# Attention scores on four 64x64 tiles of the array, in place of two of 64x128

### What does this kernel compute?

```python
q = (x @ Wq).reshape(Bx, Tx, N_HEAD, HEAD_DIM).transpose(0, 2, 1, 3)
k = (x @ Wk).reshape(Bx, Tx, N_KV, HEAD_DIM).transpose(0, 2, 1, 3)
v = (x @ Wv).reshape(Bx, Tx, N_KV, HEAD_DIM).transpose(0, 2, 1, 3)
q, k = _rope(q, k)
qg = q.reshape(Bx, N_KV, REPEATS, Tx, HEAD_DIM)
scores = jnp.einsum('bgrtd,bgsd->bgrts', qg, k) * scale
i = jnp.arange(Tx)[:, None]
j = jnp.arange(Tx)[None, :]
allowed = (j <= i) & (i - j < WINDOW)
scores = jnp.where(allowed, scores, -jnp.inf)
attn = jax.nn.softmax(scores.astype(jnp.float32), axis=-1).astype(q.dtype)
out = jnp.einsum('bgrts,bgsd->bgrtd', attn, v)
```

### What was edited?

For i > 0 the 128 queries are handled as two halves of 64, each in three or two matmuls with 64 stationary columns: half 0 meets keys of blocks 2i-2, 2i-1 (128 keys, written to the second and fourth 64 columns of the score tile) and 2i (64 keys, third); half 1 meets blocks 2i-1, 2i, 2i+1 (192 keys, second to fourth). For i = 0, half 0 meets 64 keys and half 1 meets 128. The output partitions select the half of the array's columns, the input partitions the half of its rows. The first 64 columns of a score tile are no longer written. The predicated copy reads one 64-column block, broadcast to both halves, under a mask that is cleared for half 0 in the last 64 columns.

```diff
--- before.py
+++ after.py
@@ -145,6 +145,7 @@
         sin_sb = sb("sin_sb", [P, T])
         ident = sb("ident", [P, P])
         later_key = sb("later_key", [P, REP, P], i8)
+        diagonal_key = sb("diagonal_key", [P, REP, P], i8)
         masked = sb("masked", [P, 1])
         su_in_sb = sb("su_in_sb", [P, CT])
         su_mid_sb = sb("su_mid_sb", [P, FT])
@@ -359,6 +360,11 @@
             nc.gpsimd.affine_select(out=later_key[:, :, :], in_=later_key[:, :, :], compare_op=ALU.is_gt,
                                     fill=0.0, base=0, pattern=[[0, REP], [1, P]],
                                     channel_multiplier=-1).then_inc(const_done, 1)
+
+            pool.wait_ge(const_done, 3)
+            nc.gpsimd.tensor_copy(diagonal_key[:, :, :], later_key[:, :, :]).then_inc(const_done, 1)
+            pool.wait_ge(const_done, 4)
+            nc.gpsimd.memset(diagonal_key[0:P // 2, :, P // 2:P], 0).then_inc(const_done, 1)
 
             def rotate(row, kind, n):
 
@@ -681,8 +687,15 @@
 
                     wait_apart(dve, "dve", s_ready, b * STEPS + n + 1)
                     own = s_heads(n, 1)
-                    earlier = s_heads(n, 0) if n % TT else masked[:, :].rearrange("p (a k) -> p a k", a=1).to_broadcast([P, REP, P])
-                    nc.vector.copy_predicated(own, later_key[:, :, :], earlier).then_inc(s_folded, 1)
+                    if n % TT:
+                        diagonal = S[:, n % 2, :, :, P // 2:P].rearrange("p b h (o k) -> p (b h) o k", o=1
+                                                                         ).to_broadcast([P, REP, 2, P // 2])
+                        nc.vector.copy_predicated(own.rearrange("p r (a k) -> p r a k", a=2),
+                                                  diagonal_key[:, :, :].rearrange("p r (a k) -> p r a k", a=2), diagonal
+                                                  ).then_inc(s_folded, 1)
+                    else:
+                        nothing = masked[:, :].rearrange("p (a k) -> p a k", a=1).to_broadcast([P, REP, P])
+                        nc.vector.copy_predicated(own, later_key[:, :, :], nothing).then_inc(s_folded, 1)
                     dve.wait_ge(s_folded, b * STEPS + n + 1)
                     nc.vector.tensor_reduce(negmax[:, n % 2, :], own, axis=AX.X, op=ALU.max, negate=True
                                             ).then_inc(max_done, 1)
@@ -850,14 +863,22 @@
                     if n >= 2:
 
                         pe.wait_ge(exp_done, b * STEPS + n - 1)
-                    k0, k1 = max(i - 1, 0) * P, (i + 1) * P
+                    HP = P // 2
+
+                    pieces = [(0, 2 * HP, 2 * i, 1), (1, 2 * HP, 2 * i, 2)]
+                    if i:
+                        pieces = [(0, HP, 2 * i - 2, 2), (1, HP, 2 * i - 1, 3), (0, 2 * HP, 2 * i, 1)]
                     for slot in range(2):
-                        for half in range(2):
-
-                            dst = S[:, n % 2, half, slot, 2 * P - (k1 - k0):2 * P]
-                            rows = slice(half * D, (half + 1) * D)
-                            last = nc.tensor.matmul(dst, q_stack[rows, g % 2, slot, i * P:(i + 1) * P],
-                                                    k_stack[rows, g % 2, k0:k1], start=True, stop=True)
+                        for a, col, block, blocks in pieces:
+                            for half in range(2):
+                                rows = slice(half * D, (half + 1) * D)
+                                dst = S[a * HP:(a + 1) * HP, n % 2, half, slot, :].rearrange("p (c k) -> p c k", c=4)
+                                at = col // HP
+                                step = 2 if blocks == 2 and a == 0 else 1
+                                last = nc.tensor.matmul(dst[:, at:at + (blocks - 1) * step + 1:step, :],
+                                                        q_stack[rows, g % 2, slot, i * P + a * HP:i * P + (a + 1) * HP],
+                                                        k_stack[rows, g % 2, block * HP:(block + blocks) * HP],
+                                                        start=True, stop=True)
                     last.then_inc(s_ready, 1)
 
                 def transposes(n):
```

### What did one profiled run look like?

The page is one execution under the profiler, slowest core; times in us unless marked ns, Lnnn a source line. Parts: engine busy times, 40 slices in busy tenths (PEclk is TensorE's granted clock), DMA queues, the critical chain, the costliest instruction groups (busy, mean ns, idle before and its releaser), DMA issues. The chain is left out here.

```text
span 1503.3 us, 25734 instructions
## 1 busy us (share of the span) xinstructions
PE 1440.9 (96%) x8680; PEld 1015.4 (68%) x8680; DVE 1058.3 (70%) x1770; ACT 765.8 (51%) x2806; POOL 604.1 (40%) x629
## 2 busy tenths in 40 slices
PE   5599999999999999999999999999999999999998
PEld 2486667766677666866668666686667766677665
DVE  5758884678846787468865788557884688846785
ACT  2336663456625565256643566436663466624565
POOL 3214543245432554135542354324543155432553
PEclk9799999999999999999999999999999999999999
DMA  7101212021020120212202111111212022020120
GB/s 288 36 22 45 59 26 63 13 59 44 22 71 22 43 56 10 71 25 57 47 20 52 43 43 44 48 23 43 55 31 60 17 56 47 22 57 22 43 55 24
DMA packets 51090, 70.71 MB, mean 47 GB/s; under 512 B 13072, under 2 KB 24848, under 8 KB 50448
## 3 DMA queue, kind: packets, MB, share of 16 engines
q1 hardware_dynamic: 49968, 68.34, 18.2%
q10 hardware_dynamic: 992, 0.73, 0.2%
HBM read 14.49 MB, written 4.19 MB: 12 GB/s over the span
## 5 line engine op out<-in xcount | busy, mean ns | idle before, releaser
L487 ACT ACTIVATE e_sb<-S,negmax 128x128 f32<-128x128 f32 x1024 | 362.1, 369 | 106.8 <-DVE negmax L687 106.8
L403 POOL TENSOR_SCALAR_AFFINE_SELECT p_cur<-pt_sb 128x512 f32<-128x512 f32 x256 | 185.6, 725 | 546.5 <-ACT pt_sb L497 496.2
L497 ACT ACTIVATE pt_sb<-TR 128x512 f32<-128x512 f32 x256 | 153.2, 598 | 233.6 <-PE TR L868 205.1
L859 PE MATMUL S<-k_stack,q_stack 64*128 64x256 f32 (+1 forms) x2048 | 261.5, 375 | 6.0 <-ACT e_sb L487 6.0
L897 PE MATMUL PROJ<-wo_sb,o_t 128*128 128x256 f32 x1024 | 244.3, 382 | 5.8 <-ACT o_t L502 4.6
L859 PEld LDWEIGHTS S<-k_stack,q_stack 64*128 64x128 f32 x2048 | 165.3, 186 | 109.9 <-issue 73.3
L696 DVE TENSOR_TENSOR e_sb<-e_sb,rinv 128x512 f32<-128x512 f32 x256 | 226.1, 883 | 8.7
L685 DVE COPY_PREDICATED S<-later_key,S 128x512 f32<-128x512 int8 x192 | 133.3, 694 | 118.6 <-PE S L859 118.6
L487 ACT ACTIVATION_READ_ACCUMULATOR e_sb<-S,negmax 128x1 f32 x1024 | 212.1, 207 | 0.0
L897 PEld LDWEIGHTS PROJ<-wo_sb,o_t 128*128 128x128 f32 x1024 | 184.7, 190 | 33.5 <-issue 12.9
L407 POOL TENSOR_SCALAR_AFFINE_SELECT p_prev<-pt_sb 128x512 f32<-128x512 f32 x192 | 190.9, 994 | 0.0
(11 more groups left out here) (87 smaller groups left out, 2217.2 us busy)
## 6 DMA issues: line engine op xcount, KB each, us to landing
q_stack<-qy SPq DMA_DIRECT2D x512, 64.0 KB, 2.0
k_stack<-ky SPq DMA_DIRECT2D x256, 64.0 KB, 2.0
x_in<-x SPq DMA_DIRECT2D x8, 512.0 KB, 4.1
out<-acc SPq DMA_DIRECT2D x8, 512.0 KB, 3.1
gu_stage<-w_gate_up SPq DMA_DIRECT2D x2, 1024.0 KB, 6.5
wq_stage<-wq SPq DMA_DIRECT2D x2, 1024.0 KB, 9.5
wo_sb<-wo SPq DMA_DIRECT2D x1, 2048.0 KB, 8.6
down_stage<-w_down SPq DMA_DIRECT2D x1, 1024.0 KB, 8.5
```

What stands on the lines that cost most here:

```text
L403: nc.gpsimd.affine_select(out=p_cur[:, n % 2, :, :], in_=pt_sb[:, :, :], compare_op=ALU.is_ge, fill=0.0, base=0, pattern=[[0, REP], [1, P] ...
L487: last = nc.scalar.activation(e_sb[:, n % 2, r, :], s_heads(n, 1)[:, r, :], ACT.Exp, bias=negmax[:, n % 2, r:r + 1], accum_out=rowsum[:, n ...
L497: nc.scalar.activation(pt_sb[:, :, :], TR[:, :, :], ACT.Copy).then_inc(t_copied, 1)
L859: last = nc.tensor.matmul(dst, q_stack[rows, g % 2, slot, i * P:(i + 1) * P], k_stack[rows, g % 2, k0:k1], start=True, stop=True)
```

### How fast was the old version?

| | |
|---|---|
| median of 3 runs | 1504.99 us (1502.3 to 1505.26) |
| profiled execution | 1505.06 us, its span 1503.3 us |
| TensorE (PE) busy | 1440.9 us, 96% |
| VectorE (DVE) busy | 1058.3 us, 70% |
| ScalarE (ACT) busy | 765.8 us, 51% |
| GpSimd (POOL) busy | 604.1 us, 40% |
| mean granted TensorE clock | 0.994 of full speed |

### What was predicted before the run?

The prediction took TensorE to bound the attention slots (busy 137.34 of 140 us): 0.21 us less streaming, minus 0.06 and 0.04, leaves 0.11 us x 192 slots = 21 us, so 1505 - 21 = 1484 us, range 1466 to 1535.

### Did it help?

The edit saved 2.4% of the run time.

The changed kernel took 1468.54 us (median of 4 runs, 1466.99 to 1470.34) against 1505.12 us for the kernel before (4 runs, 1502.3 to 1507.48): a ratio of 0.9759, 95% interval 0.9747 to 0.9771, or 36.6 us less. The prediction was 1484 us, a gain of 21 us, with a range of 1466 to 1535.

What follows compares the result with a forecast made beforehand.

Steps and rivals of the forecast that it cites:

- the right sign: Whole kernel: predicted faster, 1484 us against 1505, with chances faster 0.58, same 0.07, slower 0.35.
- The main cause: Score slots with an earlier block: all four tiles run at once, each query half streams 192 keys, 0.62 us instead of 0.83.
- its streaming term: Score slots with an earlier block: streaming falls from 0.83 to 0.62 us, 0.21 less in each of 192 slots.
- the price of more and smaller instructions: Score slots, 24 loads and matmuls instead of 8: four more turnovers cost 0.06 us, narrow loads that may only just hide 0.04.
- The 64 slots without an earlier block: Score slots where i is 0: half 1 still streams all 128 keys, so they gain nothing.
- almost whole: Attention slots: TensorE busy 137.34 of 140 us, so time it saves on the scores reaches the end almost whole.
- The fold at no cost: Predicated copy on VectorE: it copies the same 512 elements as before, on an engine with slack.
- has slack: VectorE in the stretch of attention slots: busy 106.95 of 140 us, so the fold was expected to fit.
- The strongest way to the other side, 1585 us: Score slots: query halves fail to overlap, 384 keys stream in 1.25 us, 0.42 more, 80 us over 192 slots; slower had 0.35.
- The case of half an overlap: Score slots: query halves overlap only half, and the kernel takes some 1520 us; slower as a whole had 0.35.

### Why the prediction had the right sign and too small a gain

**The main cause, as forecast.** The kernel went from 1505.12 to 1468.54 us because in each score slot with an earlier block (192 of the 256) every query half now streams 192 keys instead of 256 while all four 64x64 tiles of the array work at once. From the first score matmul to the first transpose such a slot took 1.07 us before and 0.82 after. With both halves put on the same half of the columns, and the matmuls otherwise unchanged, the kernel took 1577.26 us and a score slot 1.46 us instead of 0.82. With the halves on columns of their own but all 256 keys, it took 1497.88 us and the slot 1.03 us; taking 64 of the 256 keys away shortens it by the remaining 0.21 us. The prediction had four pairs of 256-key matmuls streaming for 0.83 us in a slot; 0.83 x 64 / 256 = 0.21 is its streaming term, and it came as forecast.

**The step that failed: the price of more and smaller instructions.** The prediction took 0.10 us per slot back from those 0.21, 0.06 for turnovers between matmuls and 0.04 for 24 loads that might not hide; neither size came from a run. Measured, this term is about -0.04 us: with the split alone the slot had 16 matmuls instead of 8 and was 0.04 us shorter than the 1.07 before, and going on to 24 matmuls cost nothing that shows. Within one tile 192-key matmuls follow each other after 0.16 us, what 192 keys stream, and the 24 loads run beside the matmuls. The head of a slot, before streaming is under way, is shorter: in the kernel before the second pair of matmuls started 0.32 us after the first, 0.11 more than the 0.21 that it streams; now half 1's second starts 0.21 us after its first, 0.05 more than the 0.16. The loads were narrowed to 64 columns with the same edit (0.13 us each at the head, 0.18 before), so that they are the reason is likely and not shown alone. So a slot saved 0.25 us where 0.11 was expected.

**The 64 slots without an earlier block** were put at nothing and gave 0.05 us each (0.65 to 0.60), some 3 us, from the same shorter head: the column split with all keys has 0.60 us there too.

**The step that was too generous: "almost whole".** The prediction let all of the saving through to the end because TensorE was busy 98% of a stretch of attention slots. Of 47.1 us less busy time 35.9 arrived: TensorE's idle time rose from 62.4 to 73.6 us, in its waits for the exponentials, the normalised tile, the masked tile and the copied outputs. The 98% was a mean over slots of two kinds. Counting the 32 slots of a batch row from 0 and measuring each from the start of its scores to the start of the next: slots 9 to 11, 13 to 15, 17 to 19, 21 to 23, 26, 29 and 30, 120 in the 8 rows, became 0.25 us shorter each, the whole saving and 29.8 us together; slots 1, 3, 7, 25 and 27 kept their length in 39 of 40 cases. In slot 25 VectorE is busy for 4.29 of 4.39 us both before and after, in slot 3 ScalarE for 3.77 of 3.88; what sets the length of the other three was not followed up. When each half streamed only 128 keys, scores left out (1440.52 us), 28.9 of 41.6 us arrived, and slots 3, 7 and 25 again gave nothing. The two errors pull against each other: 0.25 x 192 + 3 = 51 us by the slots and 47 by the union of TensorE's busy time, of which three quarters are the 36 us measured, against 21 forecast. Had all 51 us arrived, the kernel would have taken 1454 us, under the predicted range of 1466 to 1535; that it came out inside is luck in so far as the second error made up for part of the first.

**The fold at no cost, as forecast.** The predicated copy kept 694 ns with the broadcast source and the cleared mask; VectorE's wait for the scores ahead of it fell from 118.6 to 72.9 us. That VectorE "has slack" holds for the run as a whole (busy 1065.0 of 1467.4 us) and not for slot 25.

**The strongest way to the other side, 1585 us, did not come**: it wanted the query halves one behind the other. The run that forces them there took 1577.26 us, with 0.39 us per slot above the kernel before where 0.42 was named; that the totals agree so well is partly luck, as that run also pays 0.17 us in each of the 64 slots that the prediction left out. (The case of half an overlap comes to some 1525 us by the prediction's own terms, (1.25 + 0.62) / 2 - 0.83 = 0.105 us in 192 slots, and not to 1520.) What made it seem likely, that matmuls might wait for those ahead of them in the program, does not hold between tiles: with half 0's two pieces put ahead of half 1's, half 1 started 0.03 us into the slot, and the kernel took 1473.9 us. The Trainium skill, "TensorEngine Tiling (Array Packing)", section "Key Properties", has that different tiles can load and multiply in parallel; with four matmuls of four tiles started within 0.02 us of each other, the trace agrees.

### What carries over to other kernels?

When a matmul's mask leaves a quarter of the streamed columns unused and both its contraction and its output rows split at 64, cutting it into four tiles that each stream only what they need can save the cut streaming time in full; here three times the number of instructions cost nothing that shows. How much of it reaches the end is not one factor for the kernel (0.87, 0.76 and 0.69 over the steps here, falling as TensorE gets faster): measure each repeated slot from start to start, as the saving arrived whole where TensorE waited for nothing and not at all in the two slots seen here in which another engine was busy for nearly the whole slot. A streaming time taken as the slope between two shapes of the same line (0.104 us per pair for 128 keys) came out within 0.01 us per slot; overheads added by feeling for "more instructions" did not.

### What did the runs show of the hardware?

- Matmuls on different tiles don't keep the order of the program: a 192-key matmul on one half of the columns started 0.24 us ahead of a 64-key one on the other half that stands before it. The order still matters a little, 0.05 us in a slot of 0.82: where a load began only 0.01 us ahead of its matmul, in place of 0.11, the matmul took 0.37 us in place of 0.32.
- Going from 8 to 16 matmuls and loads in a score slot, each on half the columns, made it shorter (1.07 to 1.03 us), with the same streaming time.
- VectorE's normalising multiply, unchanged in all of these kernels, took longer the faster TensorE got: 813 ns on average at 1577 us, 883 before, 907 after, 939 at 1441 us. It goes with what GpSimd does at the time. The 207 to 209 multiplies that overlap none of GpSimd's additions and subtractions of two tiles (its TENSOR_TENSOR instructions) average 792 to 804 ns in these four kernels. The 47 to 49 that do overlap one average 855, 1254, 1390 and 1537 ns, and are overlapped for 336, 756, 893 and 1076 ns. Where no GpSimd instruction runs at all, the multiply takes 691 to 695 ns. That the one slows the other is not shown by a run that moves GpSimd's work. The growth adds (907 - 883) x 256 = 6 us of VectorE's time in a stage that the transposes wait for.
